# Reordering F, the look-ups and the last sums, and moving one group's spread from ScalarE to VectorE

**Profiler page.** How to read it: one execution, slowest core, us unless ns; L and a number is a source line. 1 busy time by engine, 2 the same in 40 slices (tenths; PEclk the granted TensorE clock), 3 DMA queues, 4 the chain that set the end, 5 groups by cost and what they waited for, 6 DMA issues and landing times.

```text
span 151.9 us, 3289 instructions
## 1 busy us (share of the span) xinstructions
PE 136.9 (90%) x1169; PEld 123.8 (81%) x1169; DVE 107.5 (71%) x397; ACT 87.9 (58%) x295; POOL 89.9 (59%) x96
## 2 busy tenths in 40 slices
PE   0199999598999978999999999999999999999993
PEld 0198457345999967998899999899999899999992
DVE  5899997789999899994265899545589945560010
ACT  3068389786968975929534395934458673420031
POOL 2687777777788877877777777777777400000000
PEclk9999999999999999999999999999999999999999
DMA  5852710000041011100000120000121100001000
GB/s 137 354 175 57 166 17 13 13 17 15 9 139 27 9 28 29 17 13 15 17 13 13 20 43 13 13 17 13 13 40 21 13 0 4 0 0 35 1 0 3
DMA packets 7350, 5.86 MB, mean 39 GB/s; under 512 B 3473, under 2 KB 6805, under 8 KB 7206
## 3 DMA queue, kind: packets, MB, share of 16 engines
q1 hardware_dynamic: 4230, 3.86, 8.4%
q0 software_dynamic: 2816, 1.45, 6.4%
q10 hardware_dynamic: 288, 0.35, 0.9%
HBM read 5.18 MB, written 0.00 MB: 34 GB/s over the span
## 4 chain that ended last, share of the span: by engine, by line
PE 56%; DVE 14%; POOL 13%; issue 6%; DMA 5%; ACT 4%; DVEq 0%; ACTq 0%
PE p_zh L888 19%; PE p_t L868 15%; POOL rows L303 13%; PE p_t L876 8%; DVE region L625 8%; PE p_x L930 5%; PE p_zh L896 3%; DMA rows<-in_tbl,idx 3%; ACT e_diag L325 2%; DMA idx<-in_ids 2%; DVE rows L541 2%; PE p_x L888 2%; DVE pairs L606 2%; PE p_x L941 1%; DVE chosen L533 1%
## 5 line engine op out<-in xcount | busy, mean ns | idle before, releaser
L303 POOL DMA_INDIRECT rows<-in_tbl,idx x88 | 89.1, 1012 | 29.3 <-issue 26.5
L888 PE MATMUL p_zh<-region 124*128 124x128 f32 x256 | 29.6, 277 | 0.0
L888 PEld LDWEIGHTS p_zh<-region 124*128 124x128 f32 x256 | 28.9, 192 | 0.5
L325 ACT COPY e_diag<-eT 32x160 f32<-32x160 f32 (+2 forms) x80 | 28.6, 358 | 0.8
L333 ACT COPY region<-p_t 124x352 f32<-124x352 f32 x32 | 14.5, 452 | 20.7 <-PE p_t L868 19.8
L760 DVE COPY L<-p_t 74x208 f32<-74x208 f32 x24 | 8.9, 371 | 22.2 <-PE p_t L876 22.2
L868 PE MATMUL p_t<-e_diag,region 128*124 128x108 f32 x128 | 17.1, 277 | 0.0
L868 PE MATMUL p_t<-e_diag,pairs 128*124 128x108 f32 x128 | 17.0, 276 | 0.0
L868 PEld LDWEIGHTS p_t<-e_diag,region 128*124 128x124 f32 x128 | 15.1, 188 | 0.5 <-issue 0.4
L868 PEld LDWEIGHTS p_t<-e_diag,pairs 128*124 128x124 f32 x128 | 15.1, 188 | 0.3 <-issue 0.2
L606 DVE TENSOR_TENSOR region<-eT,p_w 128x288 f32<-128x288 f32 (+11 forms) x42 | 12.5, 363 | 0.4
(11 more groups left out here) (118 smaller groups left out, 217.0 us busy)
## 6 DMA issues: line engine op xcount, KB each, us to landing
region<-in_L_rec_W SPq DMA_DIRECT2D x1, 1664.0 KB, 7.8
rows<-in_tbl,idx POOLq DMA_INDIRECT x88, 2.4
wt<-in_W_top SPq DMA_DIRECT2D x1, 512.0 KB
region<-in_W_top SPq DMA_DIRECT2D x1, 512.0 KB
region<-in_tbl SPq DMA_DIRECT2D x4, 125.0 KB
w<-in_L_rec_W ACTq DMA_DIRECT2D x1, 338.0 KB, 3.2
gmix<-L SPq DMA_DIRECT2D x4, 56.0 KB
gmix<-L SPq DMA_DIRECT2D x4, 30.0 KB
```

Of the source, the lines that this page charges most:

```text
L303: pool.indirect_dma_start(rows[:, t, f * EMB:(f + 1) * EMB], None, tables[f], bass.IndirectOffsetOnAxis(ap=idx[:, t, f:f + 1], axis=0),).t ...
L325: last = nc.scalar.copy(e_diag[t % 2][part, :, q, slot(f0):slot(f1)], eT[part, :, f0:f1])
L888: last = nc.tensor.matmul(out, w, x, start=(n == 0 and not cleared), stop=(n == len(terms) - 1), skip_group_check=cleared)
```

**Old kernel.**

| What | Value |
|---|---|
| Median of three runs | 154.39 us (153.94 to 154.56) |
| The profiled execution | 153.94 us, span 151.9 us |
| TensorE matmuls, busy | 136.9 us, 90% of the span |
| VectorE, busy | 107.5 us, 71% |
| ScalarE, busy | 87.9 us, 58% |
| GpSimd (gathers), busy | 89.9 us, 59% |
| TensorE idle ahead of F's matmuls until ScalarE's saves (L416) | 2.6 us |
| TensorE idle ahead of the W transposes (L960) until VectorE's save (L774) | 1.1 us |
| Granted TensorE clock | full in all slices |

**Reference program.**

```python
def _cin_layer(x_prev, x0, W, b):
    return jnp.einsum('bik,bjk,hij->bhk', x_prev, x0, W) + b[None, :, None]

x1 = _cin_layer(e, e, W1, b1)              # e: 512 x 26 x 32
x2 = _cin_layer(x1, e, W2, b2)
z = jnp.sum(jnp.concatenate([x1, x2], axis=1), axis=-1)
h = jnp.concatenate([z, dense_ctx], axis=1)
h = jnp.maximum(h @ W_top1 + b_top1, 0.0)
h = jnp.maximum(h @ W_top2 + b_top2, 0.0)
y = h @ W_top3
```

**Change tried.**

- The ids come in two transfers: those of tile 0 on SyncE's queue, the others on ScalarE's, ahead of W1. ScalarE writes the zeros of the first `e_diag`, VectorE those of the second at the start.
- F starts behind W2's transposes. The look-ups of tiles 0, 1, 2 and 3 stand behind slices 0, 4, 7 and 11 of F; `choose(1)` to `choose(3)` move on VectorE, and two transposes of tile 1's rows move ahead of `wsym_ready`.
- VectorE spreads groups 3 and 4 of tile 0, and group 3 (the fourth) of tiles 1 to 3.
- `z_sums(0)` waits for `WT` bank by bank, and `choose(3)` comes behind VectorE's saves of `WT`.
- In the last tile h1's four sums have a bank each, ScalarE and VectorE save them in turn, h2's two halves are summed one after the other, and VectorE saves y.

```diff
+        def h1_sum(t, c):
+            if t == LAST and c % 2:
+                return p_t[c // 2][0][:, 0:P]
             return p_h1[:, c * P:(c + 1) * P] if c < 2 else p_z2[:, (c - 1) * P:c * P]
...
-            sp.dma_start(idx[:, :, :], ids.rearrange("(p t) f -> p t f", t=TILES)).then_inc(ids_in, 16)
+            sp.dma_start(idx[:, 0, :], ids.rearrange("(p t) f -> p t f", t=TILES)[:, 0, :]).then_inc(ids_in, 16)
...
             pool.wait_ge(ids_in, 16)
             for t in range(TILES):
+                if t == 1:
+                    pool.wait_ge(ids_rest_in, 16)
...
         def _(act):
+            act.dma_start(idx[:, 1:TILES, :], ids.rearrange("(p t) f -> p t f", t=TILES)[:, 1:TILES, :]).then_inc(ids_rest_in, 16)
             act.dma_start(w1[:, :, :], W1).then_inc(w1_in, 16)
...
+            act.wait_ge(zero_made, 1)
+            nc.scalar.copy(e_diag[0].rearrange("p s q c -> p (s q c)"),
+                           zero[:, :].to_broadcast([P, STEPS * QUADS * COLS])).then_inc(diag_zero[0], 1)
...
-                if n == 4:
+                if n == 5:
                     spread(0, 1)
                 if n == 9:
                     spread(0, 2)
-                if n == 13:
-                    spread(0, 3)
-            spread(0, 4)
...
                 save_z(t - 1)
-                spread(t, NG - 2)
                 save_h1(t - 1)
                 spread(t, NG - 1)
...
+            def spread(t, g):
+
+                f0, f1 = GROUPS[g]
+                for q in range(QUADS):
+                    part = slice(q * EMB, (q + 1) * EMB)
+                    last = nc.vector.tensor_copy(e_diag[t % 2][part, :, q, slot(f0):slot(f1)], eT[part, :, f0:f1])
+                last.then_inc(diag_ready, 1)
...
                 group(t, NG - 2)
+
+                spread(t, NG - 2)
                 group(t, NG - 1)
...
-            for t in range(TILES):
+            for q in range(QUADS):
+                diag_ones(0, q)
+            one_hot(0)
+            first_weights()
+            for t in range(1, TILES):
                 one_hot(t)
-            first_weights()
...
-            pe.wait_ge(w2t_saved, 4)
-            pe.wait_ge(table_in, 16 * NL)
-            look_up(0)
-            pe.wait_ge(hot_ready, 2 * TILES)
             pe.wait_ge(s_ready, 1)
...
                 if n == 0:
+                    pe.wait_ge(w2t_saved, len(W2T))
+                    pe.wait_ge(table_in, 16 * NL)
+                    look_up(0)
+                if n == 1:
                     pe.wait_ge(dense_in, 16)
...
                 if n == 4:
-                    pe.wait_ge(w2t_saved, len(W2T))
                     look_up(1)
-            pe.wait_ge(chosen_ready, 1)
-            look_up(2)
-            pe.wait_ge(f_saved, len(SLICES) - 1)
-            look_up(3)
+                if n == 7:
+                    pe.wait_ge(chosen_ready, 2)
+                    look_up(2)
+                if n == 11:
+                    look_up(3)
...
             def dense_part(t):
                 if t:
                     pe.wait_ge(h1_saved, 4 * t)
+                if t == LAST:
+
+                    for chunk in (0, 1):
+                        pe.wait_ge(t_saved[chunk], TURNS * t + TURNS - 1)
...
+            def last_h2_sums():
+
+                for c in range(TOP2 // P):
+                    for k in range(TOP1 // P):
+                        if c == 0 and k % 2:
+                            pe.wait_ge(h1_saved_dve, k // 2 + 1)
+                        elif c == 0:
+                            pe.wait_ge(h1_saved, 4 * LAST + k // 2 + 1)
+                        last = nc.tensor.matmul(h2_sum(LAST, c), wt2[:, k, c * P:(c + 1) * P], h1[:, k, :],
+                                                start=(k == 0), stop=(k == TOP1 // P - 1), skip_group_check=True)
+                    last.then_inc(h2_done, 1)
```

More of the change, by code:

```diff
@@ L157, in program @@
         ident = sb("ident", [P, P])
+        zero = sb("zero", [P, 1])
         wt1 = sb("wt1", [P, 2, TOP1])
@@ L178, in program @@
         p_f = [p_t1, p_zh]
[L179 to L183, removed]
+        p_wt = [p_t[0][0], p_w, p_t[1][0], p_t[0][1]]
+        p_over, p_rows = p_t[1] + [p_z2, p_h1], [p_x, p_w, p_w, p_x]
+        ids_in, ids_rest_in, w1_in, w2_in, b1_in, small_in, dense_in, top_in = map(
+            sem, ("ids_in", "ids_rest_in", "w1_in", "w2_in", "b1_in", "small_in", "dense_in", "top_in"))
         field_in = [[sem(f"field_in{t}_{g}") for g in range(NG)] for t in range(TILES)]
-        ident_zero, ident_ready = sem("ident_zero"), sem("ident_ready")
+        zero_made, ident_zero, ident_ready = sem("zero_made"), sem("ident_zero"), sem("ident_ready")
         diag_zero = [sem("diag_zero0"), sem("diag_zero1")]
@@ L224, in f_count @@
             return sum(1 for j0, j1 in SLICES if j1 > j)
-        def h1_sum(c):
+        def h1_sum(t, c):
+            if t == LAST and c % 2:
+                return p_t[c // 2][0][:, 0:P]
             return p_h1[:, c * P:(c + 1) * P] if c < 2 else p_z2[:, (c - 1) * P:c * P]
@@ L232, in h2_sum @@
             return p_w[:, 0:P] if t == LAST and c else p_x[:, (c + 1) * P:(c + 2) * P]
+        y_sum = p_x[0:1, 0:P].rearrange("o (s q) -> o q s", q=QUADS)
         def e_psum(t):
@@ L289, in _ @@
         def _(pool):
+            nc.gpsimd.memset(zero[:, :], 0.0).then_inc(zero_made, 1)
             nc.gpsimd.memset(ident[:, :], 0.0).then_inc(ident_zero, 1)
@@ L317, in spread @@
                     if t < 2:
-                        act.wait_ge(static_ready[t], 2)
+                        act.wait_ge(static_ready[t], 1 + QUADS)
                     else:
@@ L349, in save_h1 @@
                     act.wait_ge(h2_done, t)
[L350 to L354, removed]
+                for c in range(0, TOP1 // P, 2 if t == LAST else 1):
+                    act.wait_ge(h1_done, 2 * t + (c + 1 if t == LAST else c // 2 + 1))
+                    nc.scalar.activation(h1[:, c, :], h1_sum(t, c), ACT.Relu, bias=bias[:, 2 + c:3 + c]
                                          ).then_inc(h1_saved, 1)
@@ L366, in save_y @@
                 act.wait_ge(y_done, t + 1)
-                nc.scalar.copy(yrow[0:1, :, :, t], p_x[0:1, 0:P].rearrange("o (s q) -> o q s", q=QUADS)).then_inc(y_saved, 1)
+                nc.scalar.copy(yrow[0:1, :, :, t], y_sum).then_inc(y_saved, 1)
             act.wait_ge(s_diag, 1)
@@ L419, in _ @@
                 save_f(n)
-                if n == 0:
+                if n == 1:
                     save_dense()
-                if n == 1:
                     act.wait_ge(s_ready_dve, 1)
@@ L470, in _, with diag_ones @@
             save_h2(LAST)
-            save_y(LAST)
         @block.vector
         def _(dve):
-            def diag_zeros(n):
-                nc.vector.memset(e_diag[n][:, :, :, :], 0.0).then_inc(diag_zero[n], 1)
-            def diag_ones(n):
+            def diag_ones(n, q):
                 dve.wait_ge(diag_zero[n], 1)
-                for q in range(QUADS):
-                    last = nc.vector.memset(e_diag[n][q * EMB:(q + 1) * EMB, :, q, 0:COLS:COLS - 1], 1.0)
-                last.then_inc(static_ready[n], 1)
+                nc.vector.memset(e_diag[n][q * EMB:(q + 1) * EMB, :, q, 0:COLS:COLS - 1], 1.0).then_inc(static_ready[n], 1)
             def pairs_static(n):
                 nc.vector.memset(pairs[n][:, :, 0:1], 1.0).then_inc(static_ready[n], 1)
-            diag_zeros(0)
-            diag_ones(0)
+            nc.vector.memset(e_diag[1][:, :, :, :], 0.0).then_inc(diag_zero[1], 1)
             pairs_static(0)
@@ L495, in _ @@
             nc.vector.memset(wsym[:, SINGLES0:SLOTS, MID:HALF], 0.0).then_inc(wsym_zero, 1)
[L496 to L499, removed]
             def split_rows():
                 dve.wait_ge(ids_in, 16)
+                dve.wait_ge(ids_rest_in, 16)
                 for i in range(LOOK):
@@ L545, in choose, with first_sums, first_diagonal @@
                 last.then_inc(rows_ready, 1)
-            def first_sums():
+            def first_sums(l0, l1):
                 dve.wait_ge(w1_in, 16)
-                nc.vector.tensor_tensor(pair_sum[:, :, :], w1[:, :, :], w1[:, :, :].rearrange("p l m -> p m l"), ALU.add
-                                        ).then_inc(s_sum, 1)
-                dve.wait_ge(s_sum, 1)
+                nc.vector.tensor_tensor(pair_sum[:, l0:l1, :], w1[:, l0:l1, :],
+                                        w1[:, :, l0:l1].rearrange("p l m -> p m l"), ALU.add).then_inc(s_sum, 1)
+            def first_diagonal():
+                dve.wait_ge(s_sum, 2)
                 nc.vector.tensor_copy(pair_sum[:, :, :].rearrange("p l m -> p (l m)")[:, ::FIELDS + 1],
@@ L565, in first_weights @@
                 last.then_inc(s_ready_dve, 1)
-            split_rows()
-            first_sums()
-            for t in range(TILES):
+            first_sums(0, FIELDS // 2)
+            dve.wait_ge(ident_ready, 1)
+            nc.vector.tensor_copy(ident_b[:, :], ident[:, :]).then_inc(ident_b_ready, 1)
```

(100 more changed lines are left out.)

**After the run.** New time over old: 1.0084, so slower.

The changed kernel takes 156.27 us (median of 11 runs, 155.45 to 156.68), beside 155.03 us for the kernel before in the same comparison (12 runs). The ratio is 1.0084, with a 95% interval of 1.0048 to 1.0119: slower, by 0.8%. The forecast was 0.9 us faster. The profiled execution has a span of 154.2 us against 151.9. A ratio leaves out executions over 1.5% above the fastest of their kernel, so it need not equal the quotient of the medians. The comparisons in the experiments measured the kernel before anew, at 153.43 us in the first four and 153.42 us in the last two, so kernels of different comparisons are set beside each other by their ratios and not by their times.

A forecast was written before the change was run, and what follows sets the result against it. TensorE was taken as busiest, with GpSimd's gathers pacing the last tile. Tile 3's first turn 0.35 us sooner and the tail 0.45 sum to -0.8, so 153.5 us, rounded down; the range is 152.5 to 154.7 us.

The forecast's parts named there:

- the split of the ids: Start of GpSimd's gathers: a quarter of the ids in front lands in nearer 2.4 than 3.41 us; 0.7 us counted.
- its first one: First half, TensorE: enters F sooner, losing most of its 2.6 us of waits inside F; tile 1's first turn about 1 us sooner.
- second step: Last tile: GpSimd's gathers pace it, so the gain of about 1 us at tile 1 does not reach the end.
- The spread moved to VectorE: Tile 3, fourth group: four added copies of 160 columns on VectorE, 0.2 us each, 0.85 us with their issue.
- The last dense part's new wait: Dense part of tile 3: its wait for the seventh turn's saves adds nothing, as they end ahead of its start at 135.69.
- The tail: After z's sums: four banks and the split y sum hide about 0.45 us of h2's start and y's 0.61 us.
- The gain by the reordered F and W transposes: First half, TensorE: fewer waits in F and ahead of the W transposes' later banks; tile 1's first turn about 1 us sooner.

**Why the prediction was wrong.**

The prediction took the split of the ids for a gain: a smaller first transfer lands sooner, the gathers start sooner, and it counted 0.7 us for that, of which VectorE's new copies left 0.35. The step that failed is its first one, that TensorE would enter F sooner, and with it the price of the split, which it put at nothing beside that gain. The ids did land sooner (2.2 us after their issue, and the first gather at 3.19 instead of 4.43). But the other ids now stand ahead of W1 on ScalarE's queue. W1 is issued 0.42 us later, beside W2, and its landing went from 3.2 to 8.3 us after issue. VectorE stood 4.7 us for it, TensorE's first matmul came at 12.1 instead of 7.0, and F's first slice 1.9 us later instead of sooner. That the ids go ahead of W1 could be read in the diff; the prediction does not mention W1.

The main cause of the slower kernel is this split of the ids into two transfers. With all ids in one transfer again and W1 first, and every other part of the change kept, the kernel took 0.9927 (0.9897 to 0.9956) and in a second comparison 0.9874 (0.9801 to 0.9948) of the time before. With the split alone put into the kernel before, it took 1.0155 (1.0074 to 1.0235).

The mechanism is a late weight, whichever it is. With the split in and W1 first again on its queue, W1 landed in 3.1 us, but W2, issued 0.45 us later on the other queue and behind the other ids, landed at 12.1 instead of 9.8; F's first slice started at 17.25 and the ratio was 1.0121. With W1 late but VectorE's other work moved ahead of what waits for it, F started at 16.5 and the ratio was 1.0123. The Trainium skill, in "DMA: Bandwidth & Descriptors", section "Queues, rings and completion order", says that each DMA engine goes round the queues that have work, a packet at a time, and that a transfer's completion lands only behind every earlier write of that DMA engine, across its queues. This case's traces fit that, without showing single packets: 338 KB issued 0.06 us ahead of 1,664 KB landed 8.3 us after its issue, and 3.2 us after it when issued 0.48 us ahead. Why 0.45 us later costs W2 over 2 us is not settled; in two profiles of the kernel with the ids whole, W2 landed 8.1 and 9.2 us after the same issue time, so part of it can be chance.

The prediction's second step, that GpSimd's gathers pace the last tile and swallow what comes before, did not hold in the changed kernel, and the trace before gives it little support. In that trace VectorE waited 0.21 us for tile 3's third group, but its last products ended at 123.00, and tile 3's first turn at 123.53 followed TensorE's own sums of h2; the gathers could hold TensorE back only if it came over 0.5 us sooner. In the changed kernel VectorE waited for no rows in tile 3. It came to tile 3 2.47 us later, and the last gather was issued at 115.18 instead of 119.08: 1.24 of that is the start, the rest is that the long gathers, up to 3.3 us each in the trace before, were shorter there, up to 2.2. One trace's gather times were taken for a fixed pace. With the ids whole, the runs near 152 us must have had the first turn of tile 3 about 1 us or more ahead of where the gathers were to hold it; that is worked out from spans, not seen. Where the traces do show gathers holding VectorE and, behind it, TensorE is at tile 0: in one execution of the kernel with the ids whole, VectorE waited 2.2 us for its rows and TensorE 2.1 us for VectorE.

The spread moved to VectorE was put at 0.85 us, in the last tile alone; its four copies took 0.98 to 1.24 us, and they delay the first turns of all three later tiles. TensorE waits for VectorE's products ahead of these, 1.5 us in all, in place of 0.7 us for ScalarE's save of h1. With that spread back on ScalarE the first turn of tile 3 came 1.18 us sooner in the trace, about 0.4 a tile; the time, a ratio of 1.0140 (1.0069 to 1.0211) to the kernel before, resolved no gain. So this is a second, smaller loss, and the kernel with the ids whole is faster in spite of it.

The last dense part's new wait cost nearly nothing, as forecast: from tile 3's first turn to the last z sums it took 13.36 us instead of 13.25. The tail was put at 0.45 us sooner, and that came true: from the last z sums to the saved y it took 13.06 us instead of 13.52. The gain by the reordered F and W transposes, put at 1 us, is in the trace too, behind the late start: TensorE is 5.16 us behind at its first matmul and 1.38 at its first z sums. At tile 1's first turn, where the prediction looked for it, the lag is 1.87 again, as TensorE waits 0.74 us for VectorE there. The time shows a gain only with the ids whole.

**What to carry to other kernels.**

Here 39 KB put ahead of a weight on its queue took away the weight's lead over the next large transfer, and the weight landed 5.5 us later. Before splitting an early load, list what stands behind it on that queue, what large transfer is issued about then, and which engine waits first. Where such a part is bundled with several reorderings, undo it alone: here the rest of the change was a gain. A pace read from one trace, such as that of gathers with a few long ones among them, is not yet a bound; ask of the same trace's chain of waits what released the step in question. Work moved to another engine is paid in every tile in which that engine then ends last, not in the last tile alone.

**What the runs showed of the hardware that was not expected.**

TensorE's transposes of W2 ran at two paces at the same recorded clock. A bank of four took about 0.46 us in the changed kernel (15.31 to 15.77), where TensorE had worked without a pause since 12.12, and about 0.85 us with W1 first (13.84 to 14.70), where it had stood 2.8 us for W2. The granted clock in the records is 1.00, that is the level of 2.4 GHz, in both stretches. The Trainium skill, in "TensorE: Matmul & The Clock Gate", section "What's actually happening", says that a TensorE that has been idle runs at 1.2 GHz until it has been busy for a while; the nearly halved pace agrees with that, the recorded clock does not show it. So with W1 first, W2's late landing cost twice, by the wait and by the slow transposes behind it.

A transfer of 512 B (b1), issued on ScalarE's queue behind W1, landed 6.6 us after its issue in the kernel before and 8.6 in the changed one. With W1 first and the split kept it took 3.3. The DMA issues of the kernel before and of that one:

```profile
S<-in_L_rec_b ACTq DMA_DIRECT2D x1, 0.5 KB, 6.6
```

```profile
S<-in_L_rec_b ACTq DMA_DIRECT2D x1, 0.5 KB, 3.3
```

W1 stands ahead of b1 on the queue in both, and b1 is issued at 1.16 and 1.15; what differs is W2, issued 0.06 us behind b1 in the first and 0.52 us behind it in the second. The same difference in lead went with W1's 8.3 and 3.2 us, so the lead over the large transfer may be what counts; no run varies it alone.
